# A two-layer vision tower on eight cores: residuals turned before the norm's root, roots in diagonals, weights rounded on GpSimd, copies of the distance scores on two engines

## The chip, the cores and the metric

One Trainium2 chip, all 8 of its cores. Each core computes two of sixteen images alone; nothing passes between cores. The metric is the device time in microseconds of the slowest core.

## The reference

Each image has 36 tokens of width 256 and 16 heads of 16. In short, with `ln` a layer norm without parameters:

```python
h = patches @ W.T + b + pos_embd                       # 768 -> 256
q, k, v = split(ln(h) @ qkv_w.T + qkv_b)               # layer 0: linear attention, causal by cumsum
q, k = relu(q) + 1e-6, relu(k) + 1e-6
h += (q . cumsum(k v)) / max(q . cumsum(k), 1e-6) @ out_w.T + out_b
u = bit_linear(ln(h), w1)                              # x to 8 bits by its row maximum, w to -1, 0, 1 by mean |w|
u = silu(depthwise_conv3(u) + conv_b)                  # along the tokens, 1024 channels
h += bit_linear(u, w2)
q, k = rotary(ln(h) @ w_q.T) / 4, rotary(ln(h) @ w_k.T)   # layer 1
s = softmax(causal(q . k + q . rel[j - i]))
h += (s @ v + sum_j s[i, j] rel[j - i]) @ w_o.T
z = ln(h)                                              # last FFN: top 2 of 8 LoRA experts
h += z @ base_w.T + base_b + 2 * sum_e gate_e (z @ A_e) @ B_e
```

## The kernel before

72 tokens (two images) stand in the partitions, or, turned, 256 features in two groups of 128 (the loops over `c` and `k`, `KD` = 2). Every engine has one hand-written instruction list; they meet only at semaphores, so an instruction that waits holds back all that stands behind it in its list. There is no loop over tiles: each stage runs once, and the order in the lists is the schedule. All products but the two of the quantised FFN are fp32.

The engines' parts: TensorE does the products and turns; ScalarE (ACT) takes the roots of the norms (`root`, L536), Silu, Exp, the sums of |w| (`absolute`, L559) and many copies out of PSUM; its function tables are loaded ahead by `table` (L548). VectorE (DVE) does norms, quantising and softmax. GpSimd (POOL) zeroes buffers, builds constants, rounds weights (L688), clips a part of w1 (L692) and does six of the convolution's taps (L698).

SyncE's queue loads x, the four parts of `tok_w`, positions, constants, then the weights in the order q and k of layer 0, output bias, first half of w1, v, second half of w1, output projection, w2, layer 1 (L234). Layer 1's distances `q . rel[j - i]` are computed for all 36 distances, stored to DRAM in rows (L262) and loaded back skewed (L266); the same is done with the key scores from ACT's queue (L625, L631), for the sum over distances behind softmax.

In the first layer TensorE's list has, ahead of the output projection (L385), the sum over partitions of |w2| (`weight_sum(6, (2,))`, L315), which waits for ACT's pass over w2 (L559). A norm is `norm` (L726 to L734): statistics, root on ACT, reciprocal, scaling, and only then the turn by TensorE (`columns`, L278) and a copy. Its second use (from L799) also centres (L803), takes the row maximum (L804), scales and rounds, and turns the rounded rows. Positions and residuals are added by DVE (L743, L799, L948), the maximum of softmax is subtracted by DVE (L924), and the last sums are L972.

`keep_clock` (L304) issues products of zeros, 128x512 in bf16, whose result is not used; the `WARM_` constants say how many stand at each place.

## Time and profile before

| what | us |
|---|---|
| median of two runs | 74.93 (74.33 and 75.53) |
| the profiled execution | 74.4 |
| its span on the slowest core, core 7 | 72.5 |
| spans of the other cores | 69.3 to 70.5 |
| core 7: TensorE busy, DVE busy | 60.3, 35.7 |
| core 7: ACT busy, POOL busy | 29.9, 17.6 |

The span runs from a core's first to its last instruction. TensorE's busy time includes 105 products of zeros (30.2 us). A line as L304 is a line of the kernel above; SPq and ACTq are the queues' own work of issuing transfers. Times are us from the start of the core's span, unless marked ns.

### The profile page before, as it was taken

Reading aid. Unit: us, or ns where it says so; the run is one execution under the profiler, and the core shown is the slowest. Engines: PE = TensorE matmul, PEld = TensorE weight load, DVE = VectorE, ACT = ScalarE, POOL = GpSimd, SP = SyncE. Lnnn points to the kernel's source line nnn. Section 1 sums busy time; section 2 is a strip of 40 time slices with the busy share of each in tenths; the row PEclk is TensorE's granted clock in tenths of the full one; section 3 lists DMA queues with packets and bytes.
Section 4 is the critical chain, followed back from the end, with each engine's and each line's share of the span. In section 5 each row is a group of like instructions: output and inputs, shape, how many; then the busy total and the mean of one; then the engine's idle time right before and its main releaser. Section 6 shows DMA issues by size and latency. Waiting matters only on the chain.

```text
span 72.5 us, 1132 instructions; the slowest of 8 cores (69.3 to 72.5 us)
## 1 busy us (share of the span) xinstructions
PE 60.3 (83%) x406; PEld 32.7 (45%) x406; DVE 35.7 (49%) x124; ACT 29.9 (41%) x62; POOL 17.6 (24%) x32
## 2 busy tenths in 40 slices
PE   5969999987799999999959788967926589879940
PEld 2315534753782643474313626826502157428620
DVE  0000247232463548938997471961329995261620
ACT  5200001199264055939889211066600479154110
POOL 7970080000099672008600003000004500000000
PEclk9999999999955555799999999999999999999999
DMA  0889998999995111000000000004531000000001
GB/s 0 233 168 280 307 199 169 285 433 420 351 381 206 66 51 42 1 0 5 0 0 0 0 0 9 0 0 135 163 103 41 0 0 9 0 0 0 0 0 41
DMA packets 3379, 7.43 MB, mean 102 GB/s; under 512 B 365, under 2 KB 1405, under 8 KB 3246
## 3 DMA queue, kind: packets, MB, share of 16 engines
q1 hardware_dynamic: 3168, 6.97, 30.8%
q10 hardware_dynamic: 206, 0.40, 1.9%
q8 instruction: 3, 0.05, 0.2%
q14 instruction: 2, 0.02, 0.1%
HBM read 6.51 MB, written 0.86 MB: 102 GB/s over the span
## 4 chain that ended last, share of the span: by engine, by line
PE 34%; DVE 20%; DMA 19%; ACT 11%; SPq 7%; issue 5%; DVEq 0%
PE psum L304 13%; DMA w_sb<-in_w 12%; SPq L234 6%; DMA distance_scores<-qr_sb 4%; DMA rel<-distance_scores 3%; PE psum L370 3%; PE psum L385 3%; DVE sc L924 2%; ACT w1t L559 2%; ACT L548 2%; PE psum L443 2%; DVE sc L915 2%; DVE sz L931 2%; ACT tap_here L600 2%; PE psum L505 1%
## 5 line engine op out<-in xcount | busy, mean ns | idle before, releaser
L304 PE MATMUL psum<-const-float32-0.0 128*128 128x512 bf16 x105 | 30.2, 430 | 2.8 <-DVE sc L915 2.0
L304 PEld LDWEIGHTS psum<-const-float32-0.0 128*128 128x128 bf16 x105 | 10.6, 108 | 15.8 <-issue 5.7
L548 ACT ACT_TABLE_LOAD x6 | 7.7, 1283 | 1.5 <-PEq L1053 0.7
L536 ACT ACTIVATE std<-mv,eps_col 72x1 f32<-72x1 f32 x4 | 1.2, 296 | 14.9 <-DVE mv L727 14.9
L688 POOL TENSOR_SCALAR w_sb<-w_sb,winv 128x2048 f32<-128x2048 f32 x2 | 3.9, 1967 | 10.3 <-DVE winv L764 10.3
L324 PE MATMUL psum<-tokw_sb,x_sb 128*72 128x256 f32 x12 | 5.0, 600 | 0.6 <-DMA tokw_sb<-in_tok_w 0.6
L712 POOL TENSOR_TENSOR qt<-qr_sb,top 100x288 f32<-100x288 f32 x2 | 1.7, 892 | 10.4 <-DVE top L920 10.4
L324 PEld LDWEIGHTS psum<-tokw_sb,x_sb 128*72 128x72 f32 x12 | 2.7, 234 | 3.3 <-issue 3.2
L698 POOL TENSOR_SCALAR tap_before<-g,cols_sb 128x72 f32<-128x72 f32 x6 | 2.7, 465 | 5.1 <-DVE g L828 5.1
L741 DVE TENSOR_TENSOR pos_bias<-pos_sb 72x256 f32<-72x256 f32 x1 | 0.4, 422 | 6.9 <-DMA pos_sb<-in_pos 6.9
L553 ACT ACTIVATE w1t<-w_sb 128x1024 bf16<-128x1024 f32 x2 | 2.1, 1049 | 2.9 <-DVE w_sb L791 2.9
L638 ACT ACTIVATE ph<-sc 100x288 f32<-100x288 f32 x2 | 0.9, 445 | 5.2 <-DVE sc L924 5.2
L704 POOL COPY x<-xf 128x216 f32<-128x216 f32 x2 | 0.7, 364 | 8.9 <-ACT xf L541 8.9
L692 POOL TENSOR_SCALAR w_sb<-w_sb 128x768 f32<-128x768 f32 x1 | 2.8, 2767 | 0.1
L559 ACT ACTIVATE w1t<-w_sb 128x1024 bf16<-128x1024 f32 x2 | 2.1, 1050 | 1.7 <-DMA w_sb<-in_w 1.7
L559 ACT ACTIVATE w2t<-w_sb 128x2048 bf16<-128x2048 f32 x1 | 1.9, 1912 | 2.0 <-DMA w_sb<-in_w 2.0
L460 PE MATMUL psum<-qkv_sb,x 128*108 128x256 f32 x8 | 1.9, 386 | 0.7 <-ACT s_sb L621 0.7
L600 ACT ACTIVATE tap_here<-g,cols_sb 128x72 f32<-128x72 f32 x8 | 2.2, 342 | 0.6 <-DVE g L828 0.6
L770 DVE TENSOR_TENSOR st<-psum,cols_sb 100x288 f32<-100x288 f32 x2 | 0.9, 457 | 3.0 <-PE psum L360 3.0
L791 DVE TENSOR_SCALAR w_sb<-w_sb 128x1280 f32<-128x1280 f32 (+1 forms) x3 | 2.2, 744 | 0.0
L553 ACT ACTIVATE w2t<-w_sb 128x1280 bf16<-128x1280 f32 (+1 forms) x2 | 2.1, 1050 | 0.3 <-DVE w_sb L791 0.3
L915 DVE TENSOR_TENSOR sc<-s_sb,rel 100x288 f32<-100x288 f32 x2 | 1.2, 652 | 2.1 <-DMA rel<-distance_scores 2.1
(162 smaller groups left out, 98.5 us busy)
## 6 DMA issues: line engine op xcount, KB each, us to landing
w_sb<-in_w SPq DMA_DIRECT2D x2, 512.0 KB, 9.3
w_sb<-in_w SPq DMA_DIRECT2D x1, 1024.0 KB, 11.7
qkv_sb<-in_qkv_w SPq DMA_DIRECT2D x1, 768.0 KB, 12.4
tokw_sb<-in_tok_w SPq DMA_DIRECT2D x2, 256.0 KB, 4.1
qkv_sb<-in_qkv_w SPq DMA_DIRECT2D x1, 512.0 KB, 6.3
o_sb<-in_o_w SPq DMA_DIRECT2D x2, 256.0 KB, 12.5
ffn_sb<-in_ffn_w SPq DMA_DIRECT2D x1, 392.0 KB, 10.9
tokw_sb<-in_tok_w SPq DMA_DIRECT2D x2, 128.0 KB, 4.8
```

The source lines that it names most:

```text
L234: sp.dma_start(dst, src).then_inc(sem(name), 16)
L304: pe.matmul(bank(b), zero.to_broadcast([P, P]), zero.to_broadcast([P, 512]), start=True, stop=True, skip_group_check=True)
L324: last = pe.matmul(bank(0)[0:TOK, 0:D], x_sb[:, k, :], tokw_sb[:, k, :], start=(k == 0), stop=(k == KP - 1), skip_group_check=True)
L548: nc.scalar.activation(scratch[:, n:n + 1], eps_col[:, :], func)
L553: nc.scalar.activation(wt, w, ACT.Copy, bias=-ROUND).then_inc(sem(ready), 1)
L559: nc.scalar.activation(wt, w, ACT.Abs, accum_out=wabs[:, n:n + 1]).then_inc(sem("wabs_ready"), 1)
L600: nc.scalar.activation(tap_here[:, m, :].rearrange("p (i q) -> p i q", q=L), g[:, m, :, 1:L + 1], ACT.Copy, scale=cw[:, 3 * m + 1:3 * m + ...
L688: pool.tensor_scalar(w[:, :], w[:, :], winv[:, n:n + 1], ROUND, ALU.mult, ALU.add).then_inc(sem("wround_ready"), 1)
L692: pool.tensor_scalar(w1_part(W1_FIRST, MH), w1_part(W1_FIRST, MH), ROUND - 1.0, ROUND + 1.0, ALU.max, ALU.min).then_inc(sem("w1clip_ready" ...
L698: last = pool.tensor_scalar(tap_before[:, m, :].rearrange("p (i q) -> p i q", q=L), g[:, m, :, 0:L], cw[:, 3 * m:3 * m + 1], cb[:, m:m + 1 ...
L791: dve.tensor_scalar(w, w, ROUND - 1.0, ROUND + 1.0, ALU.max, ALU.min).then_inc(sem("wclip_ready"), 1)
L915: dve.tensor_tensor(sc[0:ROWS, heads].rearrange("p h k -> p k h"), s_sb[0:ROWS, :, heads], rel[0:ROWS, :, heads], ALU.add)\
```

## The change

Most of the kernel is rearranged, with the same mathematics. In order of the stages:

- Positions are loaded once (36 rows) on ACT's queue and added by a product with the 0/1 matrix `twice`; so is the output bias, and the residual stays in PSUM bank 0. `tok_w` comes in parts of 1, 2, 2 and 1; v of layer 0 before w1; w2 in halves. 4 more products of zeros stand at the start, 4 within the embedding.
- Norms: layer 0's first centres, and the turn multiplies by a diagonal with the root (`unit0`). The second centres, turns, and scales the turned columns by a broadcast. The third turns the raw residual and subtracts the mean by a product with `neg_ident`; q stays unscaled, its root being in `slot_unit` and `slot_less`, by which the scores are turned; k and v use scaled columns. The fourth turns the raw residual against weights centred beforehand (`feature_sum`, `centre_ffn`), its root a power on POOL, applied to logits and output.
- w1 and w2 are rounded and clipped on POOL, in halves; w1 is then read as bf16 through its low half-words, with `middle` correcting the offset. The sum of |w2| follows the first FFN product. The convolution's taps are shared: five channel groups on TensorE with diagonal matrices (four with both side taps), centre taps of six on ACT, the rest on DVE.
- Layer 1: rotation of q by two partial products (`q_part`) against `rel_pair` and `rel_swap_pair`; keys by a third projection with swapped weights (`k_swap`, copied by POOL). The distance scores stand in four banks, two copied by ACT and two by DVE. 112 rows are stored to DRAM instead of 100; one of the key scores' loads is issued by SyncE.
- Softmax: the maximum, widened by ACT, is subtracted by products in the same PSUM group as the turn, and Exp reads PSUM. The denominator is an added column of v.
- Tail: router, LoRA-A and base products are unscaled, the gate is turned and multiplied with `ax`; output bias and residual are added ahead.

The core of the diff:

```diff
-TOKW_PARTS = [(0, 2), (2, 4), (4, 5), (5, 6)]
+TOKW_PARTS = [(0, 1), (1, 3), (3, 5), (5, 6)]
+STORED = 112
+WARM_FIRST, WARM_QUANT = 4, 3
+WARM_PART = {1: 3, 3: 1, 5: 0}
+ON_PE, ON_ACT = 5, 6
+W2_SUM, Q2_CUT = 400, 6
+WARM_REL, WARM_TOP, WARM_TURN, WARM_GATE = 9, 2, 3, 3
...
- if z == KP:
-  load("pos_in", pos_sb[0:TOK, 0:2, :], pos[:, 0:2, :])
  load(f"tokw{a}_in", tokw_sb[:, a:z, :], tok_w[:, a:z, :])
 load("cols_in", cols_sb[:, :], cols)
-load("rows_in", rows_sb[:, :], rows)
-load("o_bias_in", pos_sb[0:TOK, 2, :], pos[:, 2, :])
+load("v0_in", qkv0_sb[:, :, 2 * D:], qkv0_w[:, :, 2 * D:])
 load("w1a_in", w1_sb[:, 0:HID], w1[:, 0:HID])
-load("v0_in", qkv0_sb[:, :, 2 * D:], qkv0_w[:, :, 2 * D:])
-load("w2_in", w2_sb[:, :], w2)
+load("w2a_in", w2_sb[:, 0:HID], w2[:, 0:HID])
+load("w2b_in", w2_sb[:, HID:], w2[:, HID:])
+load("ffn1_in", ffn1_sb[:, :, :], ffn1_w)
+sp.dma_start(scratch_rows(y_dram, 0, ZROW, STORED, L * H), qr_sb[0:STORED].rearrange("p r h -> p (r h)")).then_inc(sem("qr_stored"), 16)
...
+pe.wait_ge(sem("pos_in"), 32)
+pe.wait_ge(sem("twice_ready"), 1)
+pe.matmul(bank(0)[0:TOK, 0:D], twice[:, :, :].rearrange("p i q -> p (i q)"), pos_sb[:, :], start=True, stop=False,
 pe.wait_ge(sem("x_in"), 16)
 for k in range(KP):
  if k in [a for a, z in TOKW_PARTS]:
+  if k > 0:
+   keep_clock(2, WARM_PART[k])
...
+pe.wait_ge(sem("centred0_ready"), 1)
+pe.wait_ge(sem("unit0_ready"), 1)
+for c in range(KD):
+ last = pe.matmul(bank(1)[:, c * TOK:(c + 1) * TOK], centred[0][0:TOK, c * P:(c + 1) * P], unit0[0:TOK, :], start=True,
+     stop=True, skip_group_check=True)
+pe.matmul(bank(0)[0:TOK, 0:D], ones[0:1, 0:TOK], o_bias[:, :], start=False, stop=False, skip_group_check=True)
+keep_clock(2, WARM_PROJECT)
...
+denominators0(1)
+weight_sum(6, (0, 1))
+keep_clock(0, WARM_VALUE, added=True)
+for i in range(NI):
+ pe.wait_ge(sem(f"v2_{i}_ready"), 2)
+ for c in range(KD):
+  for j in range(PAIRS):
+   last = pe.matmul(bank(4 + c)[32 * j:32 * j + 32, img(i)],
+       v2[0:ROWS, i, c * PAIRS + j].rearrange("p n e -> p (n e)"), st[0:ROWS, c, j, img(i)],
-weight_sum(6, (2,))
+ last = pe.matmul(bank(0)[0:TOK, 0:D], af[0][:, k, :], o0_sb[:, k, :], start=False, stop=(k == KD - 1),
...
+pe.wait_ge(sem("centred1_ready"), 1)
+columns("xt1_full", 6, centred[1], TOK, TOK)
+keep_clock(7, WARM_STEP)
+pe.wait_ge(sem("qscale_ready"), 1)
+broadcast("qb_full", 3, qscale[0:TOK, 0:1], ident)
+pe.wait_ge(sem("step1_ready"), 1)
+broadcast("sb1_full", 2, step1[0:TOK, :], ident)
+  pe.matmul(bank(7 - hf)[:, 0:MQ * TOK], middle[:, :], xqf[:, k, :].unsqueeze(1).to_broadcast([P, MQ, TOK]),
+ pe.wait_ge(sem("w1clip_ready"), hf + 1)
+   last = pe.matmul(bank(7 - hf)[:, n * TOK:(n + 1) * TOK], w1_code[:, k, m], xqf[:, k, :],
...
+weight_sum(0, (2, 3), W2_SUM)
+ last = pe.matmul(conv(m), tap_before[:, m, :], g[:, m, :, 0:L], start=False, stop=(m >= MQ), skip_group_check=True)
+ if m < MQ:
+  last = pe.matmul(conv(m), tap_behind[:, m, :], g[:, m, :, 2:L + 2], start=False, stop=True, skip_group_check=True)
...
+pe.wait_ge(sem("ffn1_in"), 16)
+pe.wait_ge(sem("hid_ready"), 2)
+feature_sum(0)
+broadcast("sb2_full", 2, rmax[0:TOK, 1:2], ident_127)
+feature_sum(1)
...
+pe.wait_ge(sem("res2_ready"), 1)
+for c in range(KD):
+ pe.matmul(bank(0)[:, c * TOK:(c + 1) * TOK], res2[0:TOK, c * P:(c + 1) * P], ident[0:TOK, 0:TOK], start=(c == 0), stop=False,
+pe.matmul(bank(0)[:, 0:KD * TOK].rearrange("p (c n) -> p c n", c=KD), mv[0:TOK, 2, 0:1].to_broadcast([TOK, P]),
+  neg_ident[0:TOK, 0:TOK].unsqueeze(1).to_broadcast([TOK, KD, TOK]), start=False, stop=True,
+pe.wait_ge(sem("rstd2_ready"), 1)
+broadcast("rb2_full", 2, rstd[0:TOK, 2:3], ident)
+projected1("q1_full", BANK_QK1[0], qkv1_sb, 0, xf[1])
+pe.wait_ge(sem("xf2_scaled_ready"), 1)
+projected1("k1_full", BANK_QK1[1], qkv1_sb, D, xf2_scaled)
+pe.wait_ge(sem("k_swap_ready"), KD)
+projected1("ks1_full", 0, k_swap, 0, xf2_scaled)
+pe.wait_ge(sem("constant_made"), MADE["rel_pairs"])
+pe.wait_ge(sem("ffn_centred"), KD)
+for n, turn in enumerate((rel_pair, rel_swap_pair)):
+ pe.wait_ge(sem("q_part_ready"), n + 1)
+   last = pe.matmul(bank(4 + j)[0:ROWS, c * 2 * L:(c + 1) * 2 * L],
+       q_part[n][r, c].rearrange("p i s -> p (i s)")[:, 0:ROWS], turn[r].rearrange("p r n -> p (r n)"),
...
+pe.wait_ge(sem("x3_ready"), 1)
+pe.wait_ge(sem("sin_k_ready"), 1)
+values1(0)
+keep_clock(3, WARM_MASK)
+pe.wait_ge(sem("q1_ready"), 1)
+pe.wait_ge(sem("k1_masked0"), 1)
+pe.wait_ge(sem("k1_masked1"), 1)
+pe.wait_ge(sem("qr_ready"), PAIRS)
...
+pe.matmul(out, row_of(sc, c, a, z), slot_unit[0:ROWS, 0:ROWS], start=(a == 0), stop=False, skip_group_check=True)
+last = pe.matmul(out, row_of(top_wide, c, a, z), slot_less[0:ROWS, 0:ROWS], start=(first and a == 0), stop=not first,
...
+turn_scores(0, 0)
+keep_clock(0, WARM_TOP, added=True)
+less_top(0, 0, False).then_inc(sem("pt_full"), 1)
+turn_scores(2, 1)
+less_top(4, 0, True)
+less_top(2, 1, False).then_inc(sem("pt_full"), 1)
+less_top(5, 1, True)
+pe.wait_ge(sem("constant_made"), MADE["rel_value"])
+pe.wait_ge(sem("constant_made"), MADE["sums_column"])
+weigh_keys(1)
+turn_distances(5, 1)
+weigh_distances(0)
+weigh_distances(1).then_inc(sem("pv1_full"), 1)
...
+pe.wait_ge(sem("res3_ready"), 1)
+columns("xt3_full", 3, res3, TOK, TOK)
+routed("router_full", 0, EXPERTS, lambda k: xf[2][:, k, :], lambda k: ffn1_sb[:, k, D + EXPAND:])
+routed("ax_full", 1, TOK, lambda k: ffn1_sb[:, k, D:D + EXPAND], lambda k: xf[2][:, k, :])
+routed("base_full", 2, D, lambda k: xf[2][:, k, :], lambda k: ffn1_sb[:, k, 0:D])
...
+act.dma_start(pos_sb[0:L, :], pos[0:L, 0, :]).then_inc(sem("pos_in"), 16)
+act.dma_start(pos_sb[L:L + 1, :], pos[0:1, 1, :]).then_inc(sem("pos_in"), 16)
+act.dma_start(o_bias[:, :], pos[0:1, 2, :]).then_inc(sem("o_bias_in"), 16)
+act.dma_start(rows_sb[:, :], rows).then_inc(sem("rows_in"), 16)
...
+absolute("w1a_in", w1_abs[:, 0:HID], w1_sb[:, 0:HID], 0)
+absolute("w1b_in", w1_abs[:, HID:], w1_sb[:, HID:], 1)
+for n in range(2):
+ nc.scalar.copy(v2[slot(n), 0, :, n, :], heads_of(0, n)).then_inc(sem("v2_0_ready"), 1)
+absolute("w2a_in", w2t_flat[:, 0:HID], w2_sb[:, 0:HID], 2)
+act.wait_ge(sem("mv_ready"), 2)
 root(1)
+to_columns("xt1_full", 6, xf[0], "xf1_ready")
+absolute("w2b_in", w2t_flat[:, HID:], w2_sb[:, HID:], 3)
 table(ACT.Silu)
...
+ part = slice(hf * MQ * D, (hf + 1) * MQ * D)
+ unbias(w2_sb[:, part], w2t_flat[:, part], "w2clip_ready", 1 + hf, "w2t_ready")
+nc.scalar.copy(res1[0:TOK, :], bank(0)[0:TOK, 0:D]).then_inc(sem("res1_ready"), 1)
...
+act.wait_ge(sem("qr_full"), 1)
+for j in range(2):
+ nc.scalar.copy(pair_columns(j), pair_distances(j)).then_inc(sem("qr_ready"), 1)
+act.wait_ge(sem("k1_added"), 1)
+nc.scalar.activation(k1_eo[:, :, 1, :], k1_f[:, :, :], ACT.Copy, scale=parity[:, 1:2]).then_inc(sem("k1_masked1"), 1)
+for c in range(KD):
+ nc.scalar.copy(two_pairs(s_sb, c, 0), pair_scores(c)[:, 0:2]).then_inc(sem("s_ready"), 1)
...
+nc.scalar.copy(top_wide[0:ROWS, heads], top[0:ROWS, heads].unsqueeze(2).to_broadcast([ROWS, HC, L])).then_inc(sem("wide_ready"), 1)
+nc.scalar.activation(ptf[0:G3, c].rearrange("p n r -> p (n r)"), bank(2 * c)[0:G3, 0:3 * ROWS], ACT.Exp).then_inc(sem("pt_ready"), 1)
...
+ w = w1_part(MQ * hf, MQ * hf + MQ)
+ link(pool.tensor_scalar(w, w, winv[:, 0:1], CODE, ALU.mult, ALU.add))
+ pool.tensor_scalar(w, w, CODE + 1.0, CODE - 1.0, ALU.min, ALU.max).then_inc(sem("w1clip_ready"), 1)
+ pool.tensor_copy(pair[:, :, 0], own[:, :, 1])
+ pool.tensor_copy(pair[:, :, 1], own[:, :, 0]).then_inc(sem("k_swap_ready"), 1)
+pool.wait_ge(sem("winv_ready"), 2)
...
+pool.tensor_tensor(q1_s[:, :, :, 0:L].rearrange("p c i q -> p (c i) q"), q_part[0][:, :, :, 0:L].rearrange("p c i q -> p (c i) q"),
+    swap[:, :, :, 0:L].rearrange("p c i q -> p (c i) q"), ALU.subtract).then_inc(sem("q1_ready"), 1)
+pool.tensor_tensor(rstd[0:TOK, 3:4], std[0:TOK, 3:4], minus_half[0:TOK, :], ALU.pow).then_inc(sem("rstd3_ready"), 1)
...
 dve.wait_ge(sem("embed_full"), 1)
-dve.tensor_tensor(h0[0:TOK, :], bank(0)[0:TOK, 0:D], pos_bias[0:TOK, :], ALU.add).then_inc(sem("h0_ready"), 1)
+moments(0, bank(0)[:, 0:D])
+dve.tensor_scalar(centred[0][0:TOK, :], bank(0)[0:TOK, 0:D], mv[0:TOK, 0, 0:1], None, ALU.subtract).then_inc(sem("centred0_ready"), 1)
+dve.tensor_scalar(unit0[0:TOK, :], ident[0:TOK, 0:TOK], rstd[0:TOK, 0:1], None, ALU.mult).then_inc(sem("unit0_ready"), 1)
...
-link(dve.tensor_tensor(res1[0:TOK, :], bank(3)[0:TOK, 0:D], h0_bias[0:TOK, :], ALU.add))
-link(dve.tensor_scalar(xn[1][0:TOK, :], res1[0:TOK, :], mv[0:TOK, 1, 0:1], None, ALU.subtract))
+dve.tensor_scalar(centred[1][0:TOK, :], bank(0)[0:TOK, 0:D], mv[0:TOK, 1, 0:1], None, ALU.subtract).then_inc(sem("centred1_ready"), 1)
+link(dve.tensor_tensor(scaled_columns.rearrange("p (k n) -> p k n", k=KD), xf[0][:, :, :],
+     bank(3)[:, 0:TOK].unsqueeze(1).to_broadcast([P, KD, TOK]), ALU.mult))
+dve.tensor_scalar(xqf[:, :, :].rearrange("p k n -> p (k n)"), scaled_columns, ROUND, ROUND, ALU.add, ALU.subtract)\
...
+dve.tensor_scalar(wscale_127[:, :], wscale[:, 1:2], 1.0 / QMAX, None, ALU.mult)
...
+for a, z in ((0, Q2_CUT // 2), (Q2_CUT // 2, MH // 2)):
+ dve.tensor_scalar(q2[:, a:z], hid[:, a:z], ROUND, ROUND, ALU.add, ALU.subtract).then_inc(sem("q2_ready"), 1)
+centre_ffn(0)
...
+moments(2, res2)
+centre_ffn(1)
+dve.wait_ge(sem("std_ready"), 3)
+dve.reciprocal(rstd[0:TOK, 2:3], std[0:TOK, 2:3]).then_inc(sem("rstd2_ready"), 1)
+dve.tensor_tensor(xf2_scaled[:, :, :], xf[1][:, :, :], root2.unsqueeze(1).to_broadcast([P, KD, TOK]), ALU.mult)\
...
+ dve.tensor_tensor(query(q_part[n]), tokens(projected(BANK_QK1[0])), angles(name), ALU.mult).then_inc(sem("q_part_ready"), 1)
+dve.wait_ge(sem("qr_full"), 1)
+for j in range(2, PAIRS):
+ dve.tensor_copy(pair_columns(j), pair_distances(j)).then_inc(sem("qr_ready"), 1)
+dve.wait_ge(sem("ks1_full"), KD)
+dve.tensor_tensor(tokens(rope[:, 1, :]), tokens(projected(0)), angles("sin_k"), ALU.mult).then_inc(sem("sin_k_ready"), 1)
+dve.tensor_scalar(k1_eo[:, :, 0, :], k1_f[:, :, :], parity[:, 0:1], None, ALU.mult).then_inc(sem("k1_masked0"), 1)
...
+dve.tensor_tensor(of(sc, c).rearrange("p (j n) k -> p j n k", n=2), pair_scores(c),
+    rel[0:ROWS, :, heads].rearrange("p k (j n) -> p j n k", n=2), ALU.add).then_inc(sem("ss_ready"), 1)
...
- dve.tensor_tensor(sc[0:ROWS, heads], sc[0:ROWS, heads], top[0:ROWS, heads].unsqueeze(2).to_broadcast([ROWS, HC, L]),
-     ALU.subtract).then_inc(sem("shift_ready"), 1)
+link(dve.scalar_tensor_tensor(out=logit[0:TOK, :], in0=bank(0)[0:TOK, 0:EXPERTS], scalar=rstd[0:TOK, 3:4],
+       in1=bias_sb[0:TOK, D + EXPAND:], op0=ALU.mult, op1=ALU.add))
...
+dve.scalar_tensor_tensor(out=y[0:TOK, half], in0=bank(6 + c)[0:TOK, 0:P], scalar=share[0:TOK, :], in1=y_base[0:TOK, half],
+      op0=ALU.mult, op1=ALU.add).then_inc(sem("y_ready"), 1)
```

## Rows read from the trace of the kernel before

**Rows 1.** The cores: span, and mean granted TensorE clock.
```profile
core 0: 69.7 us, clock 0.976
core 7: 72.5 us, clock 0.929
```
**Rows 2.** Core 7: stretch, length, busy PE/PEld/DVE/ACT/POOL (instructions), PEclk, DMA share, GB/s.
```profile
20.00:26.50 6.50, 6.50 (x38) 3.52 (x37) 3.23 (x13) 3.06 (x3) 5.38 (x3) 0.50 0.49 188
26.50:32.00 5.50, 5.50 (x26) 2.44 (x25) 3.94 (x13) 3.15 (x6) 1.23 (x1) 0.69 0.05 21
```
**Rows 3.** Windows of core 0, same columns.
```profile
0.00:24.05 24.05, 20.72 (x144) 11.18 (x145) 8.45 (x31) 8.90 (x17) 10.20 (x21) 0.93 0.83 260
24.05:38.71 14.66, 11.45 (x71) 5.51 (x70) 12.44 (x36) 10.46 (x23) 4.96 (x8) 1.00 0.05 18
38.71:45.54 6.83, 5.81 (x48) 3.49 (x46) 4.63 (x27) 1.37 (x4) 0.67 (x2) 1.00 0.01 2
45.54:51.10 5.56, 4.11 (x48) 2.30 (x36) 0.85 (x2) 2.61 (x4) 0.00 (x0) 1.00 0.41 114
51.10:58.06 6.96, 4.75 (x68) 2.78 (x69) 6.51 (x13) 3.33 (x7) 1.76 (x2) 1.00 0.08 24
58.06:60.28 2.22, 1.94 (x10) 1.06 (x9) 0.49 (x2) 1.08 (x4) 0.00 (x0) 1.00 0.04 7
60.28:67.63 7.35, 6.14 (x38) 3.79 (x36) 3.62 (x14) 2.22 (x5) 0.00 (x0) 1.00 0.00 0
67.63:69.70 2.07, 0.00 (x0) 0.00 (x0) 0.00 (x1) 0.00 (x0) 0.00 (x0) 1.00 0.12 36
```
**Rows 4.** The chain of waits of core 0: start, duration, what.
```profile
8.31 11.79 DMA w_sb<-in_w
20.12 2.01 ACT w2t L559 x2
...
22.56 0.94 PE psum L385 x4
...
23.60 0.43 DVE res L799
...
24.72 1.84 DVE xn L803
...
45.54 2.70 DMA distance_scores<-qr_sb
```
**Rows 5.** The chain of waits of core 3, the transfer of w1's second half.
```profile
7.06 9.12 DMA w_sb<-in_w
```
**Rows 6.** Timeline of core 2: the embedding's last product, behind the last part of tok_w.
```profile
9.14 0.65 PE L324 MATMUL psum<-tokw_sb,x_sb 128*72 128x256 f32 x2 [0.51 <-DMA tokw_sb<-in_tok_w]
```
**Rows 7.** Timeline of core 0: start, duration (for a group its whole stretch), what.
```profile
16.34 1.04 ACT L559 ACTIVATE w1t<-w_sb 128x1024 bf16<-128x1024 f32 x1
...
21.37 0.21 DVE L788 COPY af<-psum 128x72 f32<-128x72 f32 x1
...
24.44 1.97 POOL L688 TENSOR_SCALAR w_sb<-w_sb,winv 128x2048 f32<-128x2048 f32 x1
...
31.35 1.07 ACT L600 ACTIVATE tap_here<-g,cols_sb 128x72 f32<-128x72 f32 x4
...
36.11 1.28 ACT L548 ACT_TABLE_LOAD   x1
...
41.76 1.98 PE L285 MATMUL psum<-xf,qkv_sb 128*128 128x72 f32 x16
```
**Rows 8.** Groups by shape, core 7: busy us, mean ns, idle before them.
```profile
L304 PE MATMUL psum<-const-float32-0.0 128*128 128x512 bf16 x105 | 30.2, 430 | 2.8 <-DVE sc L915 2.0 <-PEq L1053 0.8
L692 POOL TENSOR_SCALAR w_sb<-w_sb 128x768 f32<-128x768 f32 x1 | 2.8, 2767 | 0.1
L924 DVE TENSOR_TENSOR sc<-sc,top 100x288 f32<-100x288 f32 x2 | 1.9, 1003 | 0.0
L803 DVE TENSOR_SCALAR xn<-res,mv 72x256 f32<-72x256 f32 x1 | 0.3, 349 | 0.0
```

957 lines of the change are left out of this document (508 added, 449 removed).

## The prediction

> **What bounds the kernel now.** First the table of the cores [rows 1]: core 0 and the cores like it need 69.7 us, core 7 72.5, and the run counts the slowest. The profiled execution took 74.4 us, so 1.9 lie around core 7's span; the median of the two runs, 74.93, is 0.5 above it, and my sum is made against 74.4. The windows of core 7 [rows 2] show why it is late: TensorE's granted clock stands at 0.50, the lower level of 1.2 GHz, where core 0's stage windows have 0.93 and then 1.00 [rows 3]. So I work on core 0, undisturbed, and put the slow core back at the end.
>
> Core 0's windows, cut at landmarks of its timeline, are the spine [rows 3]: 24.05 us until the second norm's statistics begin, 14.66 for quantising and the first FFN, 6.83 to the store of the distance scores, 5.56 of round trip through DRAM, 6.96 for softmax and weighted sums, 2.22 for the projection behind it, 7.35 for the last norm, router and LoRA, 2.07 for the output to land. No engine fills its windows: DVE comes nearest (12.44 of 14.66). It is a chain of latencies. Core 0's chain of waits [rows 4] shows what holds the first stage: the megabyte of w2 lands at 20.10, ACT sums its absolute values for 2.01, and only behind that sum, queued on TensorE ahead of it, comes the output projection (0.94), the add (0.43) and the statistics.
>
> **The change, stage by stage.**
>
> *To the second statistics (24.05).* Most of the position load goes away and the rest goes to ACT's queue; v0 is loaded ahead of w1; positions and the output bias become products, so two adds of 0.43 [rows 4] leave the path, and the norm's scale moves into the diagonal that turns it. TensorE now gets 16 idle products before and inside the embedding instead of 8, so it shouldn't run at its lower level there. But the last piece of tok_w landed at 9.14 on a core that was not short of clock [rows 6], so at best about 1 us comes from that. It isn't what decides: ACT sums w1 ahead of copying the values, and TensorE has that sum queued ahead of the products with the values. The second half of w1 landed at 16.18 on the core whose chain runs through it [rows 5]. Some 180 KB fewer lie ahead of it; at the 260 GB/s of the stage [rows 3] that is 0.7 us, of which I take 0.5: 15.7. Then 1.04 and about 0.2 for the sum [rows 7], 0.5 for two copies of values, 0.7 for the second image's copy and products, 0.5 for the division and its hand-overs (a 72-column DVE operation takes 0.21 [rows 7]) and 0.94 for the projection [rows 4]: 19.6. w2's sum now stands behind the second FFN product. Gain 4.4; bounds 2.9 (w1 no earlier, ten hand-overs of 0.1 more) and 5.4.
>
> *Quantising and FFN (14.66).* On core 0 the subtraction at L803 took 1.84 us [rows 4], on core 7 0.349 [rows 8]. On core 0 POOL's 1.97 us pass over w2 began 0.28 us before it [rows 7], and they ended within 0.15 of each other. The new centring reads PSUM and writes SBUF, and the w2 pass comes later: gain 1.45. The Trainium skill (VectorE: DVE Perf Modes, The perf-mode tier table) says the doubled mode needs both SBUF read ports and a PSUM operand excludes it, so the subtraction should no longer collide; the trace has the collision and can't show the new form. With the scale broadcast and multiplied into turned columns, the products begin some 0.3 earlier. The convolution gets no shorter: ACT still has the second half of w2 to sum (1.04) and the Silu table to load (1.28 [rows 7]) and reaches its six taps only at 24.1, some 0.3 behind the first half's product; at 0.27 each (four in 1.07 [rows 7]) they end at 26, TensorE's and DVE's taps at 27. I charge 0.6 against the present path, and credit 0.5 for the diagonal (gone) and the uneven 6 to 2 cut of q2. Net gain 1.65: 13.0. Rounding and clipping are now POOL's alone, four passes of 128x1024 each for w1 and w2: at the rate of L688 (2048 elements in 1.97) each takes 0.98, w1 is ready at 17.7 + 3.9 = 21.6, w2 at 24.7 + 3.9 = 28.6, and both are hidden, by quantising and by the convolution. Without that cover they cost what the first rival says.
>
> *To the distance store (6.83).* Raw residuals are turned before the root exists, which takes 0.7 us of norm off the path (root, reciprocal, scaling). But keys get a third projection, swapped weights, ahead of the distance products: 8 products take 1.98 [rows 7], so 4 more cost 1.0. q no longer waits for its rotation: the two partial products add up in PSUM, a gain of some 0.2. The copies, two banks on ACT and two on DVE in parallel, save 0.3 against two in a row, and hold back DVE's last key step by as much: it waits behind them, then the masks on both engines, then the scores; the key scores' store comes some 0.8 us later than now. That is hidden by the distance work of DVE in the next stage but one. Centring the FFN weights adds a DVE operation on either side of the statistics, 0.2 of it on the path. Gain 0.1; bounds -0.8 and +0.9.
>
> *Round trip (5.56).* The store of 100 rows takes 2.70 [rows 4]; 112 rows are stored now. I take no change; bounds from -0.3 (12% more rows) to 0.2 (the store as short as what follows it in the window, some 2.5). The Trainium skill (DMA: Bandwidth & Descriptors, Why a DMA increments its semaphore by 16 and not by 1) has a transfer of 100 rows run on 10 engines and one divisible by 16 on all; by that the sum would be some 0.5 lower. No run here shows it yet.
>
> *Softmax (6.96).* The two subtractions of L924 (1003 ns each [rows 8]) leave DVE; the maximum is subtracted by products in PSUM instead, and exp reads PSUM. The price: ACT's two widening copies and twelve more turns on TensorE, 3.0 us at the row of 8 products in 1.98 if nothing hid them. Half lie beside DVE's work. Gain 0.45; bounds -1.0 and 2.0.
>
> *Projection (2.22).* A Sqrt table load (1.28 [rows 7]) leaves ACT, but a reciprocal now waits for the product. No change.
>
> *Tail (7.35).* Raw residuals are turned beside the statistics, the root is a power on POOL, Exp needs no load, biases are added beside. Turn, copy, router, LoRA-A and base products and three idle ones end 3.5 us after the residual; then gate turn, product and the last two sums: 5.0. The power is nowhere in the trace: from 0.1 up to the 2.77 of POOL's dearest single instruction [rows 8]; I take 0.5, as for a small one, which the products hide; at 2.77 it would add 1.3. Gain 2.35; bounds 1.0 and 2.9.
>
> Sum: 4.4 + 1.65 + 0.1 + 0 + 0.45 + 0 + 2.35 = 8.95, core 0 at 60.75. Core 7 stood 2.8 behind core 0 [rows 1]; the forecast keeps half, 1.4, because which core loses the clock is not in the kernel's text. With 1.9 around the span: **64.1 us**, 14% below 74.4.
>
> **The rivals.**
> *Clipping on POOL is slow.* The only clip on POOL so far, L692, took 2767 ns for 768 elements [rows 8], 3.6 ns an element against 0.96 at L688. For it: same engine, same kind of operation. Against: it ran max before min, the new one min before max, and over another pattern. At 3.6, a half of w1 or w2 costs 0.98 + 3.7: w1 is whole at 27.1, w2 at 37.6, its bf16 copy at 38.6, and the FFN ends at 39.4 instead of 32.6. It decides from 1.8 us a clip on. 64.1 + 6.8 = **70.9**.
> *DVE's small operations wait behind POOL's passes.* As L803 did: the new kernel has several one-column operations from SBUF to SBUF (scale of w1, amax, step, scale of w2 over 127) while POOL runs eight passes. Three on the path, each for a whole pass of 0.98: **67.0**. Against: on core 0 a clip of DVE ran beside L692 unhurt.
> *TensorE loses its clock for good.* The new kernel has some 70 idle products where the old has 105 [rows 8] and waits for w1 with TensorE idle. Core 7 ran some ten microseconds at the lower level and lost 2.8 [rows 1, 2], 0.28 a microsecond. From the values on, 55 us at 1.2 GHz cost 15: 62.7 + 15 = **78**, slower than now; it is slower by 2% from 48 us on.
> *More comes than I count*: 60.8, if the first stage (1.0 more), the distance store (0.8) and softmax (1.55) all reach their upper bounds. That the change doesn't do what it says is no rival: the copies, queues and tables are plain in the code.
>
> **Chances.** Forecast 0.65 (own range 61.5 to 66.5), waiting behind POOL 0.13, slow clips 0.13, more gain 0.05, lost clock 0.04. The range 61 to 69.5 leaves out the slow clips, the lost clock and the edge below. A measurement of this kernel tells about 2% from no change. Faster by over 2% (below 73.4): all but the lost clock and a mixture of slow clips and lost clock, 0.93; within 2% 0.03; slower 0.04.
>
> **What would show it.** The second statistics begin near 19.6 on a fast core, with w1's second half landed near 15.7 and ACT's sum of it right in front of the values. POOL's clips show 1.0 or 3.7 us. No DVE operation on SBUF alone is stretched while POOL runs. The distance store is issued near 39.4, its scores are back 5.5 later, and the last sum ends 19.2 us after the store. The forecast is wrong if w1 lands later than now because v0 is ahead of it, if the granted clock falls on most cores, or if TensorE's longer queue before the store costs more than the 0.7 that the raw turn frees.

## The result, and the profile after

The changed kernel took 69.51 us (median of 13 runs, 67.86 to 70.76), the kernel before 74.61 (10 runs, 73.41 to 75.53); the ratio is 0.922, interval 0.906 to 0.937. The forecast was 64.1 in a range of 61.0 to 69.5: faster, as said, with about half of the gain, and with the median at the upper edge of the range. The ratio compares only executions in which no die is held back by a lower clock, of which the changed kernel had two in 14, so it isn't that of the medians.

The profiled execution took 69.2 us. Its cores, span and mean granted clock:

```profile
core 1: 65.3 us, clock 1.000
core 2: 64.4 us, clock 1.000
core 7: 67.4 us, clock 0.975
```

Two things part them. Cores 0, 3, 4, 5 and 7 show a short time at the lower clock, and the odd cores are 0.9 us behind the even ones. Core 1, undisturbed, in windows cut at the landmarks of [rows 3], the same columns:

```profile
0.00:20.30 20.30, 18.87 (x155) 10.46 (x156) 6.34 (x28) 6.13 (x13) 15.25 (x52) 1.00 0.89 253
20.30:34.01 13.71, 12.49 (x86) 7.63 (x84) 9.99 (x36) 10.35 (x23) 8.29 (x11) 1.00 0.27 98
34.01:40.75 6.74, 5.45 (x66) 4.70 (x65) 3.79 (x14) 1.03 (x4) 1.16 (x3) 1.00 0.00 0
40.75:46.82 6.07, 5.71 (x54) 3.23 (x54) 2.32 (x9) 2.55 (x5) 0.00 (x0) 1.00 0.38 115
46.82:55.49 8.67, 7.85 (x89) 6.99 (x89) 3.54 (x8) 2.49 (x6) 0.00 (x0) 1.00 0.07 20
55.49:57.63 2.14, 1.92 (x9) 0.96 (x8) 0.48 (x3) 0.41 (x2) 0.00 (x0) 1.00 0.04 8
57.63:63.17 5.54, 4.53 (x29) 2.79 (x27) 3.58 (x14) 0.69 (x3) 1.45 (x3) 1.00 0.00 0
63.17:65.29 2.12, 0.00 (x0) 0.00 (x0) 0.00 (x0) 0.00 (x0) 0.00 (x0) 1.00 0.12 35
```

| stage | before [rows 3] | after | change | forecast |
|---|---|---|---|---|
| to the second statistics | 24.05 | 20.30 | -3.75 | -4.4 |
| quantising and first FFN | 14.66 | 13.71 | -0.95 | -1.65 |
| to the distance store | 6.83 | 6.74 | -0.09 | -0.1 |
| round trip | 5.56 | 6.07 | +0.51 | 0 |
| softmax and weighted sums | 6.96 | 8.67 | +1.71 | -0.45 |
| projection | 2.22 | 2.14 | -0.08 | 0 |
| tail | 7.35 | 5.54 | -1.81 | -2.35 |
| output | 2.07 | 2.12 | +0.05 | 0 |
| sum | 69.70 | 65.29 | -4.41 | -8.95 |

Half of the missing 4.5 us is in one line: the softmax, where a gain was forecast, became 1.7 us longer. There TensorE is busy in 7.85 of 8.67 us; before the change DVE was (6.51 of 6.96 [rows 3]). Core 2 in its timeline, TensorE's products of that stage, start and duration (the first sum with the loaded rows is at 45.96):

```profile
46.74 0.76 PE L623 MATMUL psum<-slot_unit,sc 100*108 100x100 f32 x6
47.78 0.70 PE L629 MATMUL psum<-slot_less,top_wide 100*108 100x100 f32 x6
48.32 0.71 PE L623 MATMUL psum<-slot_unit,sc 100*108 100x100 f32 x6
48.87 1.82 PE L629 MATMUL psum<-slot_less,top_wide 100*108 100x100 f32 x18
50.62 0.54 PE L646 MATMUL psum<-v,ptf 108*64 108x51 f32 x12
51.09 0.79 PE L637 MATMUL psum<-slot_unit,sz 100*108 100x100 f32 x6
51.81 0.54 PE L646 MATMUL psum<-v,ptf 108*64 108x51 f32 x12
52.28 0.79 PE L637 MATMUL psum<-slot_unit,sz 100*108 100x100 f32 x6
52.91 1.39 PE L654 MATMUL psum<-rel_value,pstf 108*100 108x48 f32 x12
```

From 48.3 on one follows on another without a gap. The first exponentials were ready at 48.94, yet the product with them (L646) begins at 50.62, behind the eighteen records that subtract maxima.

The round trip differs by the core's number. First the chain of waits of core 1 (odd), then who issues what: SyncE and ACT on core 1, SyncE and ACT on core 2 (even).

```profile
40.75 2.55 DMA distance_scores<-qr_sb
...
43.70 3.10 DMA rel<-distance_scores
```
```profile
43.36 0.76 SPq L291 DMA_DIRECT2D rel<-distance_scores  x2
...
43.59 0.36 ACTq L807 DMA_DIRECT2D key_scores<-s_sb  x1
```
```profile
40.88 0.33 SPq L328 DMA_DIRECT2D distance_scores<-qr_sb  x1
43.31 0.71 SPq L291 DMA_DIRECT2D rel<-distance_scores  x2
...
43.73 0.33 ACTq L807 DMA_DIRECT2D key_scores<-s_sb  x1
```

Counted from the distance store, ACT issues the key scores' store at 2.85 on both. SyncE issues the two loads from 2.61 on core 1, so the second one begins (0.35 later) 0.1 behind the key scores' store; on core 2 they go from 2.43, and the second begins 0.07 ahead of it. The first loaded rows are added at 6.07 on core 1 and at 5.08 on core 2, and all odd and all even cores show these two values within 0.2. Before the change all cores had 5.5 to 5.6.

Core 7's windows show the other difference:

```profile
18.00:20.00 2.00, 1.41 (x46) 0.99 (x43) 1.88 (x8) 1.90 (x5) 0.24 (x1) 1.00 0.95 275
20.00:23.50 3.50, 3.50 (x9) 1.50 (x10) 1.50 (x5) 0.52 (x3) 3.32 (x4) 0.51 0.89 321
```

### The profile page after: what moved, and what is told of

Its sections match the earlier page's. It is cut to its first block, busy times and chain, and to the rows that moved or that the text cites. A ratio compares the mean times of both kernels' runs of the same rounds, so it can differ in the third digit from the quotient of the medians.

```text
span 67.4 us, 1317 instructions; the slowest of 8 cores (64.4 to 67.4 us)
## 1 busy us (share of the span) xinstructions
PE 58.9 (87%) x482; PEld 37.5 (56%) x482; DVE 29.9 (44%) x109; ACT 23.6 (35%) x54; POOL 26.1 (39%) x68
## 4 chain that ended last, share of the span: by engine, by line
PE 72%; DVE 11%; DMA 8%; issue 3%; DVEq 1%; SPq 0%; ACT 0%
PE psum L371 23%; PE psum L352 7%; DMA rel<-distance_scores 5%; PE psum L398 4%; DMA distance_scores<-qr_sb 4%; PE psum L629 3%; PE psum L470 3%; PE psum L694 2%; PE psum L637 2%; PE psum L623 2%; PE psum L443 2%; PE psum L654 2%; PE psum L512 2%; DVE rden L997 2%; PE psum L681 2%
## 5 line engine op out<-in xcount | busy, mean ns | idle before, releaser
L371 PE MATMUL psum<-const-float32-0.0 128*128 128x512 bf16 x71 | 22.1, 438 | 0.8 <-PEq L1297 0.8
L371 PEld LDWEIGHTS psum<-const-float32-0.0 128*128 128x128 bf16 x71 | 7.7, 114 | 9.8 <-issue 5.8
L917 POOL TENSOR_SCALAR w_sb<-w_sb,winv 128x1024 f32<-128x1024 f32 x2 | 2.2, 1120 | 2.8 <-DVE winv L980 2.7
L398 PE MATMUL psum<-tokw_sb,x_sb 128*72 128x256 f32 x12 | 3.1, 384 | 0.0
L906 POOL TENSOR_SCALAR w_sb<-w_sb,winv 128x1024 f32<-128x1024 f32 x2 | 2.2, 1116 | 2.3 <-DVE winv L980 2.3
L737 ACT ACTIVATE w_abs<-w_sb 128x1024 bf16<-128x1024 f32 x2 | 2.1, 1057 | 1.4 <-DMA w_sb<-in_w 1.4
L629 PE MATMUL psum<-slot_less,top_wide 100*108 100x100 f32 (+1 forms) x24 | 2.5, 255 | 0.0
L629 PEld LDWEIGHTS psum<-slot_less,top_wide 100*108 100x108 f32 (+1 forms) x24 | 2.4, 164 | 0.2 <-ACT top_wide L817 0.2
L470 PE MATMUL psum<-o_sb,af 128*72 128x256 f32 x4 | 1.8, 614 | 0.6 <-DVE af L1002 0.6
L770 ACT ACTIVATE psum<-g,cols_sb 128x72 f32<-128x72 f32 x6 | 2.2, 399 | 0.4 <-PE psum L507 0.4
L907 POOL TENSOR_SCALAR w_sb<-w_sb 128x1024 f32<-128x1024 f32 x2 | 2.1, 1039 | 0.2
L918 POOL TENSOR_SCALAR w_sb<-w_sb 128x1024 f32<-128x1024 f32 x2 | 2.1, 1039 | 0.2
```

What stands on the lines that cost most here:

```text
L371: pe.matmul(bank(b), zero.to_broadcast([P, P]), zero.to_broadcast([P, 512]), start=not added, stop=True, skip_group_check=True)
L398: last = pe.matmul(bank(0)[0:TOK, 0:D], x_sb[:, k, :], tokw_sb[:, k, :], start=False, stop=(k == KP - 1), skip_group_check=True)
L470: last = pe.matmul(bank(0)[0:TOK, 0:D], af[0][:, k, :], o0_sb[:, k, :], start=False, stop=(k == KD - 1), skip_group_check=True)
L629: last = pe.matmul(out, row_of(top_wide, c, a, z), slot_less[0:ROWS, 0:ROWS], start=(first and a == 0), stop=not first, skip_group_check=True)
L737: nc.scalar.activation(wt, w, ACT.Abs, accum_out=wabs[:, n:n + 1]).then_inc(sem("wabs_ready"), 1)
L770: nc.scalar.activation(conv(m).rearrange("p (i q) -> p i q", q=L), g[:, m, :, 1:L + 1], ACT.Identity, scale=cw[:, 3 * m + 1:3 * m + 2], bi ...
```

## The experiments

The theory after this comparison had three parts: TensorE's queue bounds the softmax; the order of the second load against the key scores' store sets the round trip; idle products hold back the convolution. The rivals were a chain of hand-overs, a shortage of transfer engines (or the 112 rows), and waits for ACT.

**1. The shared copies undone**, the part that gives the change its name.

```diff
-            for j in range(2):
+            for j in range(PAIRS):
                 nc.scalar.copy(pair_columns(j), pair_distances(j)).then_inc(sem("qr_ready"), 1)
...
-            for j in range(2, PAIRS):
-                dve.tensor_copy(pair_columns(j), pair_distances(j)).then_inc(sem("qr_ready"), 1)
```

> The four copies of the distance scores out of PSUM all on ACT, as in the kernel before; nothing else differs from the changed kernel. Theory (the copies lie on the path that starts the round trip): two more ACT copies of some 0.23 us, so on an undisturbed core the distance store is issued at 41.2 instead of 40.8 and every later landmark is 0.4 later; 69.9 instead of 69.5 us. Rival A (the sharing is worth nothing, because DVE's last key step moves up by the 0.52 us of its two copies and the key scores come earlier): the store is later but the first sum with the loaded rows stays within 0.1 of 46.0 to 46.8, time as the changed kernel. Rival B (the key scores' store is what the second load of distances runs into): it is issued at another moment against the two loads, so the odd cores no longer wait 3.1 us for them, or the even ones now do, a step of 1.0 us either way.

The profiled execution took 184.8 us, with TensorE slowed on all cores, so its landmarks can't be compared; the three others took 69.0, 69.95 and 70.36. So it ran again:

> The kernel of e1_copies_act once more, whose profiled execution ran with every engine slowed and so had no rows to read: all four copies of the distance scores on ACT. Theory (the copies lie on the path): the distance store is issued 6.7 us after the third statistics begin instead of 6.22, since ACT's two more copies take 0.23 each; where the loads then come is set by their order against the key scores' store, so the first sum comes 5.0 or 6.1 after the store. Rival (the sharing is worth nothing): the store is issued within 0.1 of 6.22.

The profiled execution took 108.4, the others 69.23, 69.51 and 69.75 (ratio to before 0.935, 0.928 to 0.943). In the profiled execution TensorE was about half as fast as otherwise; ACT, DVE and the queues kept their durations (so, too, in the first run, where the expectation says that every engine was slowed). So their rows can be read, on core 0, the copies and the store:

```profile
65.95 0.82 ACT L799 COPY qr_sb<-psum 100x144 f32<-100x144 f32 x4 [7.63 <-PE psum L575]
```
```profile
66.87 0.33 SPq L328 DMA_DIRECT2D distance_scores<-qr_sb  x1
```

From copies to store 0.92; with the copies shared it is 0.63 (core 1 of the changed kernel: 40.12 to 40.75, behind DVE's two copies of 0.52 together). Sharing is worth 0.3 at the store, the value of the forecast; in the timed executions it can't be told from nothing.

**2. 100 rows stored** (`STORED = 100`).

> 100 rows stored to DRAM instead of 112, in both stores; nothing else differs from the changed kernel. Theory (the 112 rows are spread over more of the transfer engines, and the odd cores' long wait has nothing to do with them): the distance store takes 2.70 again instead of 2.55, and the odd cores still wait 3.1 us for the loads; the time is 0.1 to 0.3 above the changed kernel. Rival (12 rows more are what makes the loads collide on the odd cores): the loads take 2.4 us on every core as before the change, and the slowest core is 0.6 to 0.9 faster.

Median 69.87 (69.34 to 70.56), ratio to before 0.931 (0.914 to 0.947). The odd and the even cores became alike, but at the slow value: 6.28 to 6.33 from store to sum on all eight. On core 2 the distance store took 2.71 in the chain of waits, the loads 3.18. The rival is out. The longer store puts the second load 0.26 to 0.28 behind the key scores' store on every core. That agrees with the order as the cause (the expectation had not said it of the even cores), and gives the 12 rows a price: the loads are issued at 2.77 to 2.79 instead of 2.43 or 2.61. The direction is that of the Trainium skill (DMA: Bandwidth & Descriptors, Why a DMA increments its semaphore by 16 and not by 1); the runs show 0.18 us on odd and 0.34 on even cores where the estimate by it was 0.5.

**3. The key scores' store behind the loads, on SyncE's queue.**

```diff
+            sp.dma_start(scratch_rows(z_dram, ...), s_sb[0:STORED]...).then_inc(sem("s_stored"), 16)
             sp.wait_ge(sem("s_stored"), 16)
             load_keys(sp, 0)
```

> The key scores' store is issued by SyncE's queue behind the two loads of distances, instead of by ACT's queue beside them; nothing else differs from the changed kernel. Theory (on the odd cores the store's packets come in between the first and the second load, and cost the second load 1.0 us): odd and even cores alike add the loaded rows 5.1 us after the distance store is issued, so the odd cores gain 0.9 and the span of an undisturbed core is 64.4 everywhere; the key scores come back some 0.4 later, which the products on TensorE cover. 68.6 instead of 69.5 us. Rival (the later key scores move the whole end): the wait of 1 us goes, but the distance part starts 0.4 to 1 later and the time stays at 69.5.

Median 69.53 (68.69 to 72.0). Odd and even cores no longer differ, but the trip is 5.36 to 6.0, not 5.1. SyncE's two loads, 0.7 us to issue in the changed kernel, took 1.19 to 1.75 here, so the second one came late for another reason, with the key scores' store 0.9 to 1.5 behind its start. Inconclusive on the gain.

**4. The same by a table load ahead of the store on ACT.**

```diff
+            table(ACT.Exp)
             act.wait_ge(sem("z_filled"), 16)
             act.wait_ge(sem("s_ready"), 2 * KD)
             act.dma_start(...)
-            table(ACT.Exp)
```

> ACT loads the Exp table ahead of the key scores' store instead of behind it, so the store is issued some 1.5 us later; nothing else differs from the changed kernel. Theory (the store's packets between the two loads of distances cost the odd cores 1.0 us): both loads are through before the store's packets start, the first sum with the loaded rows comes 5.0 us after the distance store is issued on every core, odd and even, and the odd cores gain 1.0. The key scores come back 1.5 later, near 50.3 on an undisturbed core, just ahead of the 51.1 at which TensorE turns them, so the softmax keeps its 11.26. 68.5 instead of 69.5 us. Rival (the key scores become the last to arrive): the loads gain the same 1.0, but the softmax grows by 0.5 to 1.2 and the time stays within 0.3 of the changed kernel.

It did not do what it was built for. ACT on core 2:

```profile
45.54 1.28 ACT L725 ACT_TABLE_LOAD   x1
45.61 0.33 ACTq L808 DMA_DIRECT2D key_scores<-s_sb  x1
```

The store was issued 0.07 us into the table load, again 2.85 after the distance store, and the trips were 5.0 to 5.1 on even and 6.1 on odd cores, as without the edit (median 70.91, 69.02 to 71.26). It tests nothing of the theory.

**5. The second load from ACT's queue, ahead of the key scores' store.** Now the order is fixed in one queue.

```diff
-            for i in range(NI):
-                load_distances(sp, i)
+            load_distances(sp, 0)
...
+            act.wait_ge(sem("qr_stored"), 16)
+            load_distances(act, 1)
             act.wait_ge(sem("z_filled"), 16)
```

> The second load of distances is issued by ACT's queue ahead of the key scores' store, the first one stays with SyncE; nothing else differs from the changed kernel. Theory (the round trip is lengthened where the second load comes behind the key scores' store, be it by 0.2 us of a longer distance store, as on the odd cores, or by an issue of SyncE that takes up to 1.9 us instead of 0.7, as in e7 and e8): with the order fixed, every core adds its first loaded rows 4.9 to 5.2 us after the distance store is issued; the odd cores gain 1.0, the softmax keeps 11.26, and the slowest core gains 0.9. Rival (the transfer engines are what is short, whatever the order): the key scores' store slows the loads in the same way, and the trip stays at 5.8 to 6.3 on most cores.

Core 5, an odd one: SyncE's load, ACT's two issues, and the sum that waits for the rows:

```profile
43.53 0.29 SPq L291 DMA_DIRECT2D rel<-distance_scores  x1
```
```profile
43.54 0.31 ACTq L291 DMA_DIRECT2D rel<-distance_scores  x1
43.95 0.39 ACTq L809 DMA_DIRECT2D key_scores<-s_sb  x1
```
```profile
46.06 0.63 DVE L1166 TENSOR_TENSOR sc<-psum,rel 100x288 f32<-100x288 f32 x1 [1.65 <-DMA rel<-distance_scores]
```

5.15 after its store at 40.91. Over the eight cores the trip is 4.81 to 5.23, the median 68.67 us (68.28 to 70.63), the ratio to before 0.922 (0.914 to 0.930). The long trips of the odd cores are gone, 0.8 to 1.0 each. In the whole time no gain is measured: the median is 0.8 lower, inside what these runs scatter, and the ratio is the same 0.922 as the changed kernel's.

The edit changes two things, though: the order, and that the second load is issued 0.34 earlier, beside the first. That the order alone sets the trip is not shown, and rows of other experiments speak against it. Core 4 of experiment 8 issues loads and store as core 2 of the changed kernel does, the second load 0.08 ahead of the store, and needed 6.10; core 6 of experiment 9 has its store 1.3 behind the second load and needed 6.53:

```profile
42.50 0.71 SPq L291 DMA_DIRECT2D rel<-distance_scores  x2
42.92 0.33 ACTq L807 DMA_DIRECT2D key_scores<-s_sb  x1
...
46.17 0.63 DVE L1164 TENSOR_TENSOR sc<-psum,rel 100x288 f32<-100x288 f32 x1 [2.60 <-DMA rel<-distance_scores]
```
```profile
43.05 0.71 SPq L291 DMA_DIRECT2D rel<-distance_scores  x2
44.72 0.33 ACTq L808 DMA_DIRECT2D key_scores<-s_sb  x1
47.14 0.63 DVE L1165 TENSOR_TENSOR sc<-psum,rel 100x288 f32<-100x288 f32 x1 [1.46 <-DMA rel<-distance_scores]
```

So in the changed kernel the order goes with the trip on all eight cores, but something besides it can make a load 1 us longer.

**6. No subtraction of the maximum.** The twelve products (24 records) and two idle ones are left out.

```diff
-            less_top(0, 0, False).then_inc(sem("pt_full"), 1)
+            turn_scores(0, 0).then_inc(sem("pt_full"), 1)
```

> The maximum of the scores is not subtracted: the twelve products that subtract it and the two idle products ahead of them are left out, while VectorE still takes the maxima and ACT still widens them. Theory (TensorE's products bound the softmax, 11.26 us from the first sum with the loaded rows to the last norm against 9.64 before the change): the 24 records of 255 ns less their overlap are 2.2 us of TensorE's queue, all on the path; the stage takes 9.0 to 9.5 and the time falls by 1.8 to 2.2, to 67.5. Rival (the stage is a chain of hand-overs in which the products hide beside VectorE and ACT): it falls by 0.5 at most, and the wait goes to ACT's exponentials or the key scores' sum.

On core 2 the stage from the first sum to the division (L1174) took 7.23 where the changed kernel has 8.66; to the last norm it is 9.82 instead of 11.26. So 1.44 of this stage go with these products and the two idle ones; the 2.2 of the expectation was too much. Yet the median was 70.45 (69.11 to 72.06). Core 7's windows, from the first sum on, show what took the gain back there:

```profile
47.95:51.80 3.85, 2.32 (x27) 1.96 (x28) 3.21 (x6) 1.50 (x4) 0.00 (x0) 1.00 0.15 45
51.80:60.40 8.60, 8.37 (x46) 6.09 (x45) 0.75 (x4) 1.23 (x4) 0.00 (x0) 0.50 0.00 0
```

Core 5 fell at the same place. Cores 0 and 3 fell too, but at 37 and 38 us, ahead of the first product that the edit touches, so their loss is not the edit's.

**7. Turns as transposes, too.** The maximum isn't subtracted and the root is left out.

```diff
-                    pe.matmul(out, row_of(sc, c, a, z), slot_unit[0:ROWS, 0:ROWS], start=(a == 0), stop=False, ...)
+                    last = pe.transpose(out, row_of(sc, c, a, z), ident[0:ROWS, 0:ROWS])
```

> As e4_no_top (the maximum is not subtracted), and the twelve turns of scores and distance sums are plain transposes, which leave the root out, instead of products with a diagonal. Before the change three transposes of 100x108 took 0.44 us in three records; the three products with a diagonal take 0.72 in six. Theory (TensorE's queue bounds the softmax also without the maximum): twelve turns save 0.09 each, 1.1 in all, and the stage from the first sum to the last norm goes from the 9.8 us of e4_no_top to 8.7. Rival (without the maximum's products the chain of hand-overs between DVE, TensorE and ACT bounds it): the stage stays at 9.5 to 9.8.

Three turns took 0.44 in three records instead of 0.72 in six. From the first sum to the products with the distance values it was 4.68 on core 7, against 5.34 in experiment 6 (core 1) and 6.95 in the changed kernel (core 1), all at full clock. That is 0.66 of the 1.1 expected, the rest being hand-overs: TensorE waits 0.89 for ACT's exponentials here. The Trainium skill (Perfetto Trace Analysis, Transposes) asks for transposes where a turn is meant; the rows put 0.09 on each 100x108 turn that is a product instead. But every core then fell to the lower clock between 50 and 55 us, and the median was 70.53 (69.65 to 74.37). In its four executions 24 of 32 cores show a mean clock of 0.93 or less, in those of experiment 6 11 of 32, in those of the changed kernel 7 of 112. Core 0:

```profile
50.00:52.00 2.00, 1.11 (x16) 0.92 (x15) 1.20 (x3) 1.06 (x3) 0.00 (x0) 0.77 0.00 0
52.00:54.00 2.00, 2.00 (x20) 1.65 (x20) 0.00 (x0) 0.42 (x1) 0.00 (x0) 0.50 0.00 0
```

Core 1 of the changed kernel has TensorE busy in all of 50.00:52.00, and 1.00. Whether the shorter products or their being transposes cost the clock, no run separates.

**8. One idle product ahead of the taps** (`WARM_TAPS` 1 instead of 6).

> One idle product instead of six ahead of the convolution's products on TensorE; nothing else differs from the changed kernel. Theory (the idle products hold back the clearing of the bank that ACT's fifth tap needs, and the side taps on TensorE, by 1.1 us): the first side tap starts at 25.6 instead of 26.7 on an undisturbed core, and the stage from the second to the third statistics takes 13.4 to 13.6 instead of 14.23; 0.7 us less in the end where the clock holds. Rival A (the side taps wait for ACT's centre taps anyway, which start at 25.0 behind the table load): 14.0 or more. Rival B (the idle products carried the clock): more cores show the lower level from 25 us on, and the slowest core is 1 to 3 us later.

The stage between the second and the third statistics took 13.17 on all cores, after 14.23: 1.05 gained, more than expected. In the changed kernel, core 1:

```profile
25.13 1.47 PE L371 MATMUL psum<-const-float32-0.0 128*128 128x512 bf16 x6
...
26.65 0.34 PE L512 MATMUL psum<-g,tap_before 128*128 128x72 f32 x2
```

ACT's first tap had been there since about 25.3. With one idle product the side taps began 5.25 us after the second statistics instead of 6.35. No core lost its clock in the profiled execution, which took 67.09; the median of five was 70.1, with at least one core at 68.3 to 68.8 in each of the other four. And the trip was 6.0 to 6.4 on even cores too: SyncE took 1.40 to 1.88 us to issue the two loads on seven cores, where it had taken 0.70 to 0.76. The eighth is core 4, shown in experiment 5.

**9. Idle products ahead of the output projection.** `keep_clock(0, 3, added=True)` behind the attention's last product.

> Three idle products added behind the last product of the first attention, in the 0.6 us in which TensorE waits for the division ahead of the output projection; nothing else differs from the changed kernel. Theory (the five cores that lost the clock at 19.7 to 20.1 us lost it over this gap): no core shows the lower level there, all second statistics come 10.6 us after the first ones instead of 11.4 to 11.5, the third 14.2 after the second instead of 14.6, and the slowest core is 1.2 faster; the projection itself starts at most 0.1 later. Rival (the fall has nothing to do with the gap): the same share of cores falls at the same place, time as the changed kernel.

Median 70.88 (68.13 to 71.45). No core fell at 20 us, where five of eight had in the changed kernel's profile. But the other experiments, without these products, show none to two cores falling there, so one profile proves nothing; and two cores fell elsewhere, at 38 and at 41 us. Undecided.

**10. and 11. What helped, together.** First the loads of 5 with the taps of 8; then, in addition, DVE subtracts the maximum from the key distances in its idle time.

```diff
+                dve.tensor_tensor(of(sz, c), key_distances(c), top[0:ROWS, heads]...to_broadcast([ROWS, HC, L]), ALU.subtract)...
...
-            less_top(4, 0, True)
-            less_top(5, 1, True)
```

> e10_loads_shared with the one idle product ahead of the taps of e7_taps_sooner. Theory: the two gains add, the stage between the second and the third statistics takes 13.2 and the trip 5.0, so an undisturbed core spans 63.2 to 63.4 where the changed kernel has 64.4 to 65.3; the slowest core is 1 to 2 us faster than in the changed kernel, by what the clock leaves. Rival (the clock takes it back): the undisturbed cores are as fast as said, but the idle products were needed, and the slowest core shows 10 us at the lower level in most executions, time as the changed kernel.

> e11_loads_taps, and in the distance part of the softmax DVE subtracts the maximum from the key distances while it waits for the key scores, instead of six products on TensorE (twelve records). Theory (TensorE's queue bounds the softmax): the products left need 1.2 us less, the two subtractions of 0.6 to 1.0 lie in DVE's idle 48.2 to 49.1, and the stage takes 10.1 to 10.4 instead of 11.26; an undisturbed core spans 62.2. Rival A (DVE becomes the last): the sums come 0.5 to 1.0 later than TensorE wants them and the stage keeps 10.9 to 11.3. Rival B (with TensorE less busy the clock falls at 50 us, as in e4 and e6): the stage shows 10.2 on cores with the clock and 11.5 to 12.5 on most others, and the slowest core gains nothing over e11.

The first spans 63.1 to 65.0 over the cores of its profile, with the trip at 5.1 to 5.7. Its executions are of two kinds, 66.78 and 67.11 where no core shows a clock below 0.96, and five from 69.8 to 70.5 with a core at 0.92 (median 69.91). The second has a median of 68.28 (66.64 to 69.11), ratio to before 0.900 (0.892 to 0.908), the lowest of the study. Core 0, from the first sum to the division:

```profile
44.60:52.67 8.07, 7.78 (x82) 6.00 (x79) 4.29 (x10) 2.83 (x8) 0.00 (x0) 1.00 0.10 31
```

0.6 less than in the changed kernel, half of what the theory gave. With these products gone, every core of its profile kept a granted clock of 1.00 from 46 to 60 us. The rows name a cause, which no run tested: ACT's list has the issue of the key scores' load ahead of the copies that widen the maxima. With their store issued behind a load of distances, that issue comes 1.08 after the first sum instead of 0.58, the first of these copies 1.75 after it instead of 1.16:

```profile
45.68 0.30 ACTq L296 DMA_DIRECT2D zs<-key_scores  x1
...
46.35 0.87 ACT L817 COPY top_wide<-top 100x288 f32<-100x288 f32 x2 [1.45 <-DVE top L1167]
```

## Why the prediction was right and wrong

The direction, the stage of the largest gain and seven of the eight stages within 0.7 us were right; the size of the whole was not. In the order of its steps:

- **First stage, 4.4 forecast, 3.75 measured.** The w2 sum did leave the path. But "ACT's sum of it right in front of the values" was wrong: ACT was done with w1's second half at 16.15 and waited for TensorE, whose list of products ended at 17.14. That is 0.2 behind the 16.94 of the sum, and the rest is some 0.1 in each term: 0.6 for the copies (0.5 taken), 0.8 for the second image (0.7), 0.58 from its products to the projection (0.5), 1.05 for the projection (0.94), and 0.1 from there to the statistics. The division's reciprocals are the dearest part of DVE's list, 0.53 each where 0.21 was the row taken, but they end at 18.62, level with the products with the values (18.56), so they cost little:

```profile
17.55 1.07 DVE L997 RECIPROCAL rden<-psum 128x72 f32<-128x72 f32 x2
```

- **Quantising and FFN, 1.65 and 0.95.** The subtraction took 0.48 out of PSUM beside a running POOL pass, and from the second statistics to the first product it is 3.36 us where core 1 had 4.92: 1.56 gained of the 1.75 in the sum. The step that failed is the convolution, charged at 0.1 net: from the first product to the residual it is 10.35 us on core 1 where it was 9.71, 0.6 longer. TensorE's taps were to end 7.4 after the statistics and ended 8.5 after them. The idle products of experiment 8 held them back by 1.05, and were not in the working at all.
- **Distance store, 0.1 and 0.09.** The 0.3 for the shared copies is what experiment 1 shows; the other terms are not measured one by one, so that their sum came out may be luck.
- **Round trip, 0 and +0.5 on odd, -0.5 on even cores.** Here the sentence "the key scores' store comes some 0.8 us later than now. That is hidden" failed. It is true of the data's own reader. But the later store is issued at the same moment as the loads, and on the odd cores, where it goes between the two, they took 1.0 longer. Before the change it went 1.5 us after the distance store, 1.3 ahead of the loads. Experiment 5 takes the 1.0 away; why other experiments have long trips without this order stays open. The odd cores are outside the bounds (0.3 lost to 0.2 gained).
- **Softmax, -0.45 and +1.7.** The largest miss, outside its bounds (2.0 gained to 1.0 lost), so the bounds were wrong too. The term that was guessed came out: half of the "twelve more turns", 1.5, on the path, where experiment 6 finds 1.44 to 1.61 with two idle products. Two costs were put at nothing. The turns that were there before are now products with a diagonal, of two records instead of one: 0.66 by experiment 7. And behind the last exponentials everything is longer, which no experiment changed: the products with the distance values take 1.39 instead of 0.65, and the denominator, now a column of the same products, has its reciprocal (0.26, from 55.19 on core 1) behind them; the prediction names it only in the next stage, as even with a table load. From these products to the first division it was 0.77 on core 0 before the change and is 1.72 on core 1, 0.95 lost. Before, core 0:

```profile
57.29 0.65 PE L491 MATMUL psum<-rel_value,pstf 108*36 108x48 f32 x24
...
58.06 0.49 DVE L945 TENSOR_TENSOR a<-psum,rden 100x128 f32<-100x128 f32 x2 [0.38 <-PE psum L491]
```

  After, core 1:

```profile
53.77 1.39 PE L654 MATMUL psum<-rel_value,pstf 108*100 108x48 f32 x12
```

  With both costs taken out, the way from the first sum to the products with the distance values is 4.68 (experiment 7) where it was 6.19, so of the 2.0 credited for L924 some 1.5 were there to gain. -1.5, 1.6, 0.66 and 0.95 make the 1.7. The prediction had read "No engine fills its windows: DVE comes nearest (12.44 of 14.66)", and so passed over 6.51 of 6.96 in this window: DVE bounded it, and the change put TensorE in its place.
- **Tail, 2.35 and 1.81.** Two terms were too small: turn to idle products, 3.5 in the sum, took 3.83 (57.63 to 61.46), and the rest 1.7 instead of 1.5. The power was 0.57 with 0.19 ahead of it, against 0.5, so it ended at 59.65, 0.2 behind the router's product (59.44) that was to hide it, and DVE waited for it. But that cost nothing: the gate was ready at 61.01, and its turn went behind TensorE's idle products. The other terms of this stage were not tested.

```profile
59.08 0.57 POOL L933 TENSOR_TENSOR rstd<-std,minus_half 72x1 f32<-72x1 f32 x1
...
59.79 0.22 DVE L1190 SCALAR_TENSOR_TENSOR logit<-psum,rstd,bias_sb 72x8 f32<-72x8 f32 x1 [1.08 <-POOL rstd L933]
...
60.66 0.35 DVE L1199 SCALAR_TENSOR_TENSOR gate<-logit,best,expo 72x128 f32<-72x128 f32 x1 [0.37 <-ACT expo L832]
...
61.30 0.23 PE L702 MATMUL psum<-cols_sb,gate 72*128 72x72 f32 x1
```

- **The slow core, 1.4 and 2.1** (67.4 less 65.3). The lower clock was taken as an accident of one core; in these runs some core nearly always has it. In the changed kernel's 14 executions the slowest core is above 67.3 in twelve. With 4.5 from the stages, these 0.7 make the profiled 69.2 where 64.1 was forecast; the time around the span was 1.8 of 1.9.

Of the rivals, slow clipping is out: POOL's clips took 1.04 for 1024 elements, not 3.7. So is waiting behind POOL: DVE's one-column operations took 0.14 to 0.21 while its passes ran. The lost clock did not come for good. It came for 7 to 10 us in the two experiments that took the most work from TensorE's softmax, and cost more than the work saved: 68.9 on core 7 in experiment 6, against 62.9 on core 2. That less work is what brings it is not shown: experiment 11 took half as much away, and in it 4 of 48 cores have a mean clock of 0.93 or less, about as few as in the changed kernel.

## What to carry to other kernels

When a change moves work from a bounding engine to another, add up the second engine's whole queue over the stage, from rows of the same form (a product with a diagonal is not a transpose), and set it against the window before crediting a gain. A transfer that is "hidden" for its reader may still stand beside one that is not: compare issue times of all queues, to 0.1 us, and fix the order in one queue where it matters. And where many cores must all keep TensorE's clock, a gain on an undisturbed core is not yet a gain of the slowest.

## What the runs showed of the hardware

- On ACT, a DMA that stands behind a table load in the list is issued 0.07 us after the load begins; the 1.28 us don't hold it back (experiment 4).
- Even and odd cores differ in a store of 112 rows: loads follow it at 2.42 to 2.47 us on even and 2.61 to 2.64 on odd ones in every kernel with 112 rows; with 100 rows in experiment 2 at 2.77 to 2.79 on both.
- SyncE took 1.2 to 1.9 us instead of 0.7 to issue its two loads of distances in experiments 3, 7, 8 and 9, on most cores, and on none in the changed kernel, 2, 4 and 6; the second began 0.35 after the first everywhere. Its list in 7 to 9 is that of the changed kernel. A 16 KB transfer of instructions runs at that moment for about 1 us in all of these, mostly from 2.3 to 3.0 after the distance store, with and without the long issue, so whether it is the cause stays open. On the six cores where it came 3.4 to 3.7 after that store (two each in experiments 6, 7 and 9, all at the lower clock then) the trip was 5.5 to 6.5, though the key scores' store was 1.2 us or more behind the second load; on four of them the sum waited for the load.
- In both profiled executions with all copies on ACT, TensorE ran at about half its speed or less on all cores, with a granted clock of 1.00 recorded on most of them; the timed executions of the same kernel did not. The cause is open.
